# Pair sums on rows 0 to 63 and the tail pass on rows 64 to 111, in tiles of 64 rows

## The chip, the cores and the metric

The kernel runs on one core of a Trainium2 chip. The metric is the device time of one execution in microseconds (us). Engines are named as in the profile: PE (TensorE, matmuls), PEld (its weight loads), DVE (VectorE), ACT (ScalarE), POOL (GpSimd) and SP (SyncE). L272 is line 272 of the kernel's file.

## The reference

512 samples each look up 32 embeddings of 32 numbers. Two layers of a compressed interaction network follow, and then three dense layers.

```
e   = stack([tbl_f[ids[:, f]] for f in 32 fields], axis=1)      # 512 x 32 x 32
for W in (filter_0, filter_1):                                   # 1024 x 128, 4096 x 128
    z    = einsum('bhd,bmd->bhmd', e, prev)                      # prev is e at first, then cur
    cur  = relu(einsum('bpd,pn->bnd', z.reshape(b, h * m, d), W))
out = sum over d of both layers' cur                             # 512 x 256
h   = relu([out, dense_ctx] @ W_top1 + b_top1)
h   = relu(h @ W_top2 + b_top2)
y   = h @ W_top3
```

## The kernel before

The samples form four tiles of 128. For one tile, four of the 32 embedding dimensions are one group of work, so there are 32 groups of 4 x 128 columns. All matmuls of the loop have 512 moving columns, one PSUM bank.

Layer 1 works on squares of sums: a product of two fields comes from the square of their sum, and the filter is arranged to fit. For a group, the embeddings are split into a high and a low part and their squares' remainders, called the tail, likewise. They are written to `xn`, PE turns them (`turn`, L264), and ACT copies the result to `xt` (`evacuate`, L458). `xt` has 112 rows: 0 to 31 are the high parts of the 32 fields, 32 to 63 the low parts, and 64 to 111 the tail in three blocks of 16. Four **pair sums** (`pair_sums`, L272) multiply `xt` by `pick`, a matrix of zeros and ones whose rows 64 to 111 are zero, into the bank `ps_u`. ACT squares each bank (L463) and copies its high part to `z_hi` (L467), and DVE makes the low part `z_lo` (L607). The **tail pass** (`tail_layer1`, L278) multiplies the same 112 rows of `xt` by `w0t_r`, whose rows 0 to 63 are zero, and opens the sum in the bank `ps_c1`. Four times three **pair passes** (`pairs_layer1`, L283, L284, L286) complete it. ACT and DVE then make `c1_hi` (L471), `c1_lo` (L612) and the running sum `s1` (`add_s1`, L620 or L623), which raises `c1_free`.

Layer 2 is the bulk: for each of a group's four dimensions, eight banks of three product passes each (`products_bank`, L292, L293, L296). ACT scales half of these banks by the embeddings into `prod` (L489), which POOL adds up (L197, L200, L205), and DVE multiplies and adds the other half (L676).

The order on PE is written out by hand. A group has 16 steps s. Each step issues one bank for ACT (`act_bank`), then whatever of the next group is due, then one bank for DVE (`dve_bank`) that belongs to the chunk two before. Due are pair sum 0, 1, 2, 3 at s = 0, 3, 6, 9, the pair passes 0 to 3 at s = 4, 7, 10, 13 with the tail pass ahead of the first, and the turn of the group after at s = 12. Engines meet through semaphores: a pair sum waits for the bank that DVE has read (`low_squared`), the tail pass for `c1_free`. DVE also folds the features of a finished tile of samples (L650, L654) in the second group of each later tile.

POOL starts with the gathers of the embeddings, one indirect DMA for each field of a tile (L188): 32 for tile 0, the first 12 for tile 1, and the others spread over the groups. PE's warm-up (L392) waits for the first 28 gathers of tile 0. Before the loop, the pair sums, the tail pass and the pair passes of group 0 run in a row. After the loop the dense layers follow: L348 contracts over 16 rows, L349, L350 and L359 over 128, for three tiles of samples at once (384 columns) and then for the last tile (128 columns).

Of the kernel before, what the change touches and what calls it, by code (L numbers as in the profile page):

```python
# [9 lines left out]
P = 128  # L10
# [15 lines left out]
ROWS = 2 * FIELDS + 3 * TAIL  # L26
TAIL_AT, TAIL_LO_AT = 2 * FIELDS, 3 * FIELDS
# [12 lines left out]
SUMS_AT = {0: 0, 3: 1, 6: 2, 9: 3}  # L40
L1_AT = {4: 0, 7: 1, 10: 2, 13: 3}
# [6 lines left out]
FIRST_GATHERS = 12  # L48
# [10 lines left out]
def gathers_at(g, c):  # L59

    spread = [(1, f) for f in range(FIRST_GATHERS, FIELDS)]
    early = D_GROUP * 5
    step = D_GROUP * g + c
    if step < early:
        return spread[step * len(spread) // early:(step + 1) * len(spread) // early]
    step -= early
    t, f = 2 + step // FIELDS, step % FIELDS
    return [(t, f)] if t < TILES else []

def cin_tower(nc, dense, ids, tables, w_top1, b_top1, w_top2, b_top2, w_top3, w0_a, w0_b, w1, out):
# [3 lines left out]
    with ExitStack() as ctx:  # L75
        def sb(name, shape, dt=f32):
            return ctx.enter_context(nc.sbuf_tensor("sb_" + name, shape, dt))

        def sem(name):
            return ctx.enter_context(nc.semaphore(name))  # L80

        ids_sb = sb("ids", [P, TILES, FIELDS], i32)
        emb = sb("emb", [P, TILES, FIELDS, DIM])
        xn = sb("xn", [P, 2, D_GROUP, ROWS], f32r)
        tail_raw = sb("tail_raw", [P, 2, D_GROUP, TAIL])
        xt = sb("xt", [P, 2, D_GROUP * P], f32r)
# [11 lines left out]
        w0t_r = sb("w0t_r", [P, MAPS], f32r)  # L98
# [3 lines left out]
        pick = sb("pick", [P, KQ, P], f32r)  # L102
# [34 lines left out]
        ps_c1, ps_u, ps_act, ps_dve = banks[0], banks[1], banks[2:2 + ACT_RING], banks[2 + ACT_RING:]  # L137

        ids_in, w0_in, w1_in, mlp_in = map(sem, ("ids_in", "w0_in", "w1_in", "mlp_in"))
        gathered = [sem(f"gathered_{t}") for t in range(TILES)]  # L140
        most_gathered = sem("most_gathered")
        ident_steps, pick_steps, pick_turned, pick_ready = map(sem, ("ident_steps", "pick_steps", "pick_turned", "pick_ready"))
        w0_steps, diag_summed, w0_ready = map(sem, ("w0_steps", "diag_summed", "w0_ready"))
        w1_hi_ready, lo_staged, w1_lo_ready = map(sem, ("w1_hi_ready", "lo_staged", "w1_lo_ready"))
# [14 lines left out]
        def sums_bank(n, kq):  # L159

            return ps_act[kq - 1] if n == 0 and kq else ps_u
# [22 lines left out]
        @block.gpsimd  # L184
        def _(pool):
            def gather(t, f):
                landed = most_gathered if t == 0 and f < WARM_AFTER else gathered[t]
                nc.gpsimd.indirect_dma_start(  # L188
                    out=emb[:, t, f, :], out_offset=None, in_=tables[f],
                    in_offset=bass.IndirectOffsetOnAxis(ap=ids_sb[:, t, f:f + 1], axis=0)).then_inc(landed, 16)  # L190

            def add_products(chunk):

                pool.wait_ge(products, STEPS_CHUNK * (chunk + 1))
                first = chunk % 2 * STEPS_CHUNK
                both = prod[:, first:first + STEPS_CHUNK, :].rearrange("p k n -> p (k n)")
                nc.gpsimd.tensor_tensor(out=gpair[:, :], in0=both[:, 0:2 * BANK], in1=both[:, 2 * BANK:4 * BANK],  # L197
                                        op=ALU.add).then_inc(sums, 1)
                pool.wait_ge(sums, SUM_STEPS * chunk + 1)
                nc.gpsimd.tensor_tensor(out=gsum[:, :], in0=gpair[:, 0:BANK], in1=gpair[:, BANK:2 * BANK],  # L200
                                        op=ALU.add).then_inc(sums, 1)
                pool.wait_ge(sums, SUM_STEPS * chunk + 2)
                if chunk >= FOLD_RING:
                    pool.wait_ge(stt_done, STT_CHUNK * (chunk - FOLD_RING) + 2)
                nc.gpsimd.tensor_tensor(out=gfold[:, chunk % FOLD_RING, :], in0=gsum[:, 0:BANK // 2],  # L205
                                        in1=gsum[:, BANK // 2:BANK], op=ALU.add).then_inc(sums, 1)

            def x_rows(n):
                t, d0 = n // GROUPS_TILE, D_GROUP * (n % GROUPS_TILE)
                return emb[:, t, :, d0:d0 + D_GROUP].rearrange("p f d -> p d f")  # L210

            def make_tail(n):
                if n % GROUPS_TILE == 0:
                    pool.wait_ge(gathered[n // GROUPS_TILE], 16 * FIELDS)
                if n >= 4:
                    pool.wait_ge(staged, 2 * (n - 3))
                else:
                    pool.wait_ge(staged_first, 2 * (n - 1))
                rows = x_rows(n)
                nc.gpsimd.tensor_tensor(out=tail_raw[:, n % 2, :, :], in0=rows[:, :, 0:TAIL], in1=rows[:, :, TAIL:2 * TAIL],  # L220
                                        op=ALU.mult).then_inc(tail_made, 1)

            def x_low_part(n):
                pool.wait_ge(x_high, n + 1)
                nc.gpsimd.tensor_tensor(out=xn[:, n % 2, :, X_LO], in0=x_rows(n), in1=xn[:, n % 2, :, X_HI].bitcast(f32),
                                        op=ALU.subtract).then_inc(staged, 1)

            def tail_low_part(n):
                pool.wait_ge(tail_high, n + 1)
                nc.gpsimd.tensor_tensor(out=xn[:, n % 2, :, T_LO], in0=tail_raw[:, n % 2, :, :],  # L230
                                        in1=xn[:, n % 2, :, TAIL_AT:TAIL_AT + TAIL].bitcast(f32),
                                        op=ALU.subtract).then_inc(staged, 1)

            nc.gpsimd.memset(ident[:, :], 0.0).then_inc(ident_steps, 1)
            pool.wait_ge(ident_steps, 1)
            nc.gpsimd.affine_select(out=ident[:, :], in_=ident[:, :], compare_op=ALU.not_equal, fill=1.0, base=0,
                                    pattern=[[-1, P]], channel_multiplier=1).then_inc(ident_steps, 1)
            pool.wait_ge(ids_in, 16)
            for f in range(FIELDS):
                gather(0, f)  # L240
            for f in range(FIRST_GATHERS):
                gather(1, f)
            for g in range(GROUPS):
                for c in range(D_GROUP):
                    for t, f in gathers_at(g, c):
                        gather(t, f)
                    if c == 0 and g + 2 < GROUPS:
                        make_tail(g + 2)
                        x_low_part(g + 2)
                    if c == 1 and g + 2 < GROUPS:  # L250
                        tail_low_part(g + 2)
                    add_products(D_GROUP * g + c)

        @block.tensor
        def _(pe):
# [11 lines left out]
            def pair_sums(n, kq):  # L267
                if kq == 0:
                    pe.wait_ge(evacuated, n + 1)
                elif n >= 1:  # L270
                    pe.wait_ge(low_squared, KQ * n + kq)
                nc.tensor.matmul(sums_bank(n, kq)[:, :], pick[0:ROWS, kq, :], xt[0:ROWS, n % 2, :],  # L272
                                 start=True, stop=True).then_inc(summed, 1)

            def tail_layer1(n):
                if n >= 1:
                    pe.wait_ge(c1_free, n)
                nc.tensor.matmul(ps_c1[:, :], w0t_r[0:ROWS, :], xt[0:ROWS, n % 2, :], start=True, stop=False)  # L278

            def pairs_layer1(n, kq):  # L280
                low = z_lo[:, (KQ * n + kq) % Z_LO_RING, :]
# [16 lines left out]
            def act_bank(chunk, i):  # L298
                k = STEPS_CHUNK * chunk + i
                if k >= ACT_RING:  # L300
                    pe.wait_ge(products, k + 1 - ACT_RING)
                products_bank(chunk, 2 * i, ps_act[k % ACT_RING], act_full)
# [7 lines left out]
            def group(g):  # L310
                pe.wait_ge(hi_ready, g + 1)
                for s in range(STEPS):
                    chunk, i = D_GROUP * g + s // STEPS_CHUNK, s % STEPS_CHUNK
                    act_bank(chunk, i)
                    if g + 1 < GROUPS:
                        if s in SUMS_AT:
                            pair_sums(g + 1, SUMS_AT[s])
                        if s in L1_AT:
                            if L1_AT[s] == 0:
                                tail_layer1(g + 1)  # L320
                            pairs_layer1(g + 1, L1_AT[s])
                    if g + 2 < GROUPS and s == TURN_AT:
                        turn(g + 2)
                    if g == GROUPS - 1 and s == TURN_AT:
                        turn_features(EARLY, ps_c1)
                    if chunk >= BEHIND:
                        dve_bank(chunk - BEHIND, i)
# [66 lines left out]
            for kq in range(KQ):  # L394
                pair_sums(0, kq)
            tail_layer1(0)
            for kq in range(KQ):
                pairs_layer1(0, kq)
# [345 lines left out]
```

## Time and profile before

| what | us |
|---|---|
| median of three runs | 926.73 (924.47 to 926.83) |
| the profiled execution, its own time | 926.38 |
| its span, first to last instruction | 924.6 |
| PE busy | 875.9 |
| PEld busy | 707.8 |
| ACT busy | 768.6 |
| DVE busy | 755.5 |
| POOL busy | 737.5 |

The span is what the trace covers; the execution's own time is a little longer. Busy times of engines overlap each other, so they don't add up to the span. PE's matmuls are pipelined: a matmul of 512 columns is recorded with 0.39 us, but the next one starts 0.23 us after it, so the distance between starts is the measure of what PE can do. The weight load of a matmul is a record of its own (PEld) and usually lies beside the matmul before.

### The profile page before, as it was taken

The page shows a single profiled execution, that of the slowest core. Times are in us where ns is not written, and L with a number is a line of the kernel's source. Part 1 is how long each engine was busy: PE and PEld are TensorE (multiplying, and loading weights), DVE is VectorE, ACT ScalarE, POOL GpSimd, SP SyncE. Part 2 cuts the span into 40 slices and gives each one's busy share as a digit, 9 for nine tenths or more (in the row PEclk, how much of TensorE's full clock was granted, in tenths as well). Part 3 has the DMA queues.
Part 4 walks back from the last instruction along what each step waited for, and adds up shares of the span by engine and source line. Part 5 has one row for each costly group of instructions (what it writes and reads, how often), then busy time and mean ns, then how long its engine had stood idle before and what let it go on. Part 6 is the DMA issues. An engine that isn't in the chain of part 4 may idle for free.

```text
span 924.6 us, 14304 instructions
## 1 busy us (share of the span) xinstructions
PE 875.9 (95%) x3868; PEld 707.8 (77%) x3868; DVE 755.5 (82%) x2366; ACT 768.6 (83%) x2460; POOL 737.5 (80%) x608
## 2 busy tenths in 40 slices
PE   1279999999999999999999999999999999999999
PEld 0157888888888788888888778888888878888865
DVE  4028888888888988888888988888888998888891
ACT  2179988998898889889988889899898888988852
POOL 6779888988888889888888888877777777777660
PEclk9999999999999999999999999999999999999999
DMA  6000000000000000000000000000000000000000
GB/s 177 13 11 3 4 3 4 4 4 3 4 3 4 2 4 4 4 3 4 2 4 4 3 4 3 4 3 1 2 1 0 1 1 1 1 0 1 1 1 0
DMA packets 9337, 6.87 MB, mean 7 GB/s; under 512 B 4279, under 2 KB 7959, under 8 KB 9256
## 3 DMA queue, kind: packets, MB, share of 16 engines
q0 software_dynamic: 4096, 2.11, 1.5%
q1 hardware_dynamic: 4002, 3.28, 1.3%
q8 instruction: 30, 0.49, 0.2%
q10 hardware_dynamic: 1158, 0.57, 0.2%
q14 instruction: 51, 0.42, 0.1%
HBM read 5.95 MB, written 0.00 MB: 6 GB/s over the span
## 4 chain that ended last, share of the span: by engine, by line
PE 87%; DVE 5%; POOL 3%; issue 2%; ACT 2%; DMA 1%; ACTq 0%
PE bank L292 24%; PE bank L296 23%; PE bank L293 23%; POOL sb_emb L188 3%; PE bank L272 3%; PE bank L286 3%; PE bank L283 3%; PE bank L284 3%; DVE sb_acc L676 3%; PE bank L264 1%; DVE sb_w0m L654 1%; ACT sb_prod L489 1%; PE bank L359 1%; PE bank L278 1%; PE bank L349 1%
## 5 line engine op out<-in xcount | busy, mean ns | idle before, releaser
L489 ACT ACTIVATE sb_prod<-bank,sb_emb 128x128 f32<-128x128 f32 x2048 | 576.6, 376 | 86.5 <-PE bank L296 84.2
L676 DVE SCALAR_TENSOR_TENSOR sb_acc<-bank,sb_emb,sb_acc 128x128 f32<-128x128 f32 x1792 | 502.4, 341 | 46.8 <-PE bank L296 46.5
L292 PE MATMUL bank<-sb_w_hi,sb_c_hi 128*128 128x512 f32 x1024 | 403.5, 394 | 2.6 <-DVE sb_acc L676 1.7
L296 PE MATMUL bank<-sb_w_hi,sb_c_lo 128*128 128x512 f32 x1024 | 399.6, 390 | 0.0
L293 PE MATMUL bank<-sb_w_lo,sb_c_hi 128*128 128x512 f32 x1024 | 399.4, 390 | 0.0
L197 POOL TENSOR_TENSOR sb_gpair<-sb_prod 128x1024 f32<-128x1024 f32 x128 | 307.5, 2402 | 109.8 <-ACT sb_prod L489 109.8
L292 PEld LDWEIGHTS bank<-sb_w_hi,sb_c_hi 128*128 128x128 f32 x1024 | 192.5, 188 | 46.4 <-DVE sb_acc L676 6.3
L296 PEld LDWEIGHTS bank<-sb_w_hi,sb_c_lo 128*128 128x128 f32 x1024 | 192.2, 188 | 41.7 <-DVE sb_c_lo L612 0.4
L293 PEld LDWEIGHTS bank<-sb_w_lo,sb_c_hi 128*128 128x128 f32 x1024 | 192.6, 188 | 39.5
L200 POOL TENSOR_TENSOR sb_gsum<-sb_gpair 128x512 f32<-128x512 f32 x128 | 175.8, 1374 | 10.0
L188 POOL DMA_INDIRECT sb_emb<-tbl,sb_ids x128 | 123.2, 962 | 28.2 <-issue 15.5
L607 DVE TENSOR_TENSOR sb_z_lo<-bank,sb_z_hi 128x512 fp32r<-128x512 f32 x128 | 88.3, 690 | 37.9 <-ACT sb_z_hi L467 37.0
L205 POOL TENSOR_TENSOR sb_gfold<-sb_gsum 128x256 f32<-128x256 f32 x128 | 94.8, 741 | 10.0
L676 DVE SCALAR_TENSOR_TENSOR sb_acc<-bank,sb_emb,sb_gfold 128x128 f32<-128x128 f32 x256 | 77.9, 345 | 23.1 <-PE bank L296 21.9
L463 ACT ACTIVATE bank<-bank 128x512 f32<-128x512 f32 x128 | 80.5, 629 | 0.6 <-PE bank L272 0.6
L467 ACT ACTIVATE sb_z_hi<-bank 128x512 fp32r<-128x512 f32 x128 | 76.6, 599 | 4.1
L272 PE MATMUL bank<-sb_xt,sb_pick 112*128 112x512 f32 x128 | 50.8, 401 | 4.2 <-DVE sb_z_lo L607 3.5
L286 PE MATMUL bank<-sb_z_lo,sb_w0q_hi 128*128 128x512 f32 x128 | 50.7, 396 | 1.8 <-DVE sb_z_lo L607 1.8
L283 PE MATMUL bank<-sb_z_hi,sb_w0q_hi 128*128 128x512 f32 x128 | 50.7, 396 | 0.4 <-ACT sb_z_hi L467 0.4
L284 PE MATMUL bank<-sb_z_hi,sb_w0q_lo 128*128 128x512 f32 x128 | 50.5, 394 | 0.0
L272 PEld LDWEIGHTS bank<-sb_xt,sb_pick 112*128 112x128 f32 x128 | 23.9, 188 | 11.6 <-DVE sb_z_lo L607 6.1
L286 PEld LDWEIGHTS bank<-sb_z_lo,sb_w0q_hi 128*128 128x128 f32 x128 | 24.4, 191 | 7.6 <-DVE sb_z_lo L607 2.3
(78 smaller groups left out, 396.6 us busy)
## 6 DMA issues: line engine op xcount, KB each, us to landing
sb_emb<-tbl,sb_ids POOLq DMA_INDIRECT x128, 2.4
sb_wt<-W_top SPq DMA_DIRECT2D x2, 512.0 KB
sb_w0m<-w_a ACTq DMA_DIRECT2D x1, 256.0 KB
sb_w0m_b<-w_b ACTq DMA_DIRECT2D x1, 256.0 KB
sb_ids<-ids SPq DMA_DIRECT2D x1, 64.0 KB, 3.0
sb_wt_d<-W_top SPq DMA_DIRECT2D x1, 32.0 KB
sb_dense<-dense_ctx SPq DMA_DIRECT2D x1, 32.0 KB
sb_w0t<-w_a ACTq DMA_DIRECT2D x1, 24.0 KB
```

The lines of the kernel that those rows point to most:

```text
L188: nc.gpsimd.indirect_dma_start(out=emb[:, t, f, :], out_offset=None, in_=tables[f], in_offset=bass.IndirectOffsetOnAxis(ap=ids_sb[:, t, f: ...
L197: nc.gpsimd.tensor_tensor(out=gpair[:, :], in0=both[:, 0:2 * BANK], in1=both[:, 2 * BANK:4 * BANK], op=ALU.add).then_inc(sums, 1)
L200: nc.gpsimd.tensor_tensor(out=gsum[:, :], in0=gpair[:, 0:BANK], in1=gpair[:, BANK:2 * BANK], op=ALU.add).then_inc(sums, 1)
L205: nc.gpsimd.tensor_tensor(out=gfold[:, chunk % FOLD_RING, :], in0=gsum[:, 0:BANK // 2], in1=gsum[:, BANK // 2:BANK], op=ALU.add).then_inc( ...
L272: nc.tensor.matmul(sums_bank(n, kq)[:, :], pick[0:ROWS, kq, :], xt[0:ROWS, n % 2, :], start=True, stop=True).then_inc(summed, 1)
L286: nc.tensor.matmul(ps_c1[:, :], w0q_hi[:, kq, :], low, start=False, stop=kq == KQ - 1).then_inc(l1_steps, 1)
L292: nc.tensor.matmul(bank[:, :], hi, w1_hi[:, cols], start=True, stop=False)
L293: nc.tensor.matmul(bank[:, :], hi, w1_lo[:, cols], start=False, stop=False)
L296: nc.tensor.matmul(bank[:, :], lo, w1_hi[:, cols], start=False, stop=True).then_inc(full, 1)
L489: last_product = nc.scalar.activation(prod[:, k % PROD_RING, cols], bank[:, cols], ACT.Copy, scale=emb[:, t, h, d0 + c:d0 + c + 1])
L607: nc.vector.tensor_tensor(out=z_lo[:, k % Z_LO_RING, :], in0=bank[:, :], in1=z_hi[:, kq, :].bitcast(f32), op=ALU.subtract).then_inc(low_sq ...
L676: nc.vector.scalar_tensor_tensor(out=so_far, in0=bank[:, j * MAPS:(j + 1) * MAPS], scalar=emb[:, t, h, d:d + 1], in1=before, op0=ALU.mult, ...
```

## The change

The tail pass moves from s = 4 to s = 3, right behind pair sum 1. On POOL, the first gather of tile 1 is preceded by a gather of its first 64 samples alone, and is itself issued after the other eleven and a wait for that half.

```
+            nc.gpsimd.indirect_dma_start(
+                out=emb[0:P // 2, 1, 0, :], out_offset=None, in_=tables[0],
+                in_offset=bass.IndirectOffsetOnAxis(ap=ids_sb[0:P // 2, 1, 0:1], axis=0)).then_inc(half_gathered, 16)
-            for f in range(FIRST_GATHERS):
+            for f in range(1, FIRST_GATHERS):
                 gather(1, f)
+            pool.wait_ge(half_gathered, 16)
+            gather(1, 0)
...
-                nc.tensor.matmul(sums_bank(n, kq)[:, :], pick[0:ROWS, kq, :], xt[0:ROWS, n % 2, :],
+                nc.tensor.matmul(sums_bank(n, kq)[:, :], pick[0:TAIL_AT, kq, :], xt[0:TAIL_AT, n % 2, :],
...
-                nc.tensor.matmul(ps_c1[:, :], w0t_r[0:ROWS, :], xt[0:ROWS, n % 2, :], start=True, stop=False)
+                nc.tensor.matmul(ps_c1[:, :], w0t_r[TAIL_AT:ROWS, :], xt[TAIL_AT:ROWS, n % 2, :], start=True, stop=False)
...
                         if s in SUMS_AT:
                             pair_sums(g + 1, SUMS_AT[s])
+                            if SUMS_AT[s] == 1:
+                                tail_layer1(g + 1)
                         if s in L1_AT:
-                            if L1_AT[s] == 0:
-                                tail_layer1(g + 1)
                             pairs_layer1(g + 1, L1_AT[s])
```

## Rows read from the trace of the kernel before

**Rows 1.** The page: busy time of PE, and the chain that ended last.
```profile
PE 875.9 (95%) x3868; PEld 707.8 (77%) x3868; DVE 755.5 (82%) x2366; ACT 768.6 (83%) x2460; POOL 737.5 (80%) x608
PE 87%; DVE 5%; POOL 3%; issue 2%; ACT 2%; DMA 1%; ACTq 0%
PE bank L292 24%; PE bank L296 23%; PE bank L293 23%; POOL sb_emb L188 3%; PE bank L272 3%; PE bank L286 3%; PE bank L283 3%; PE bank L284 3%; DVE sb_acc L676 3%; PE bank L264 1%; DVE sb_w0m L654 1%; ACT sb_prod L489 1%; PE bank L359 1%; PE bank L278 1%; PE bank L349 1%
```

**Rows 2.** PE's timeline (start, duration); busy PE, PEld, DVE, ACT, POOL in a stretch.
```profile
270.89 0.40 PE L278 MATMUL bank<-sb_xt,sb_w0t_r 112*128 112x512 f32 x1
...
295.18 0.19 PEld L272 LDWEIGHTS bank<-sb_xt,sb_pick 112*128 112x128 f32 x1
295.40 0.40 PE L272 MATMUL bank<-sb_xt,sb_pick 112*128 112x512 f32 x1
...
295.63 0.40 PE L292 MATMUL bank<-sb_w_hi,sb_c_hi 128*128 128x512 f32 x1
...
297.01 0.40 PE L278 MATMUL bank<-sb_xt,sb_w0t_r 112*128 112x512 f32 x1
...
324.86 0.40 PE L278 MATMUL bank<-sb_xt,sb_w0t_r 112*128 112x512 f32 x1
...
200.00:226.00 26.00, 26.00 (x118) 21.41 (x118) 22.61 (x73) 23.45 (x76) 22.99 (x20) 1.00 0.02 4
```

**Rows 3.** Waits of PE: 100 to 880 us, then two of the whole run.
```profile
PE bank L292 <- DVE sb_acc L676: 1.7, 3, 0.6
PE bank L272 <- DVE sb_z_lo L607: 1.7, 3, 0.6
...
PE bank L272 <- DVE sb_z_lo L607: 3.5, 6, 0.8
PE bank L272 <- ACT sb_xt L458: 0.7, 1, 0.7
```

**Rows 4.** Timeline of PE and of PEld in the dense layers after the loop.
```profile
902.07 0.91 PE L348 MATMUL bank<-sb_dense_t,sb_wt_d 16*128 16x384 f32 x2
902.90 0.91 PE L349 MATMUL bank<-sb_f,sb_wt 128*128 128x384 f32 x2
903.65 0.81 PE L350 MATMUL bank<-sb_f,sb_wt 128*128 128x384 f32 x2
904.39 0.91 PE L348 MATMUL bank<-sb_dense_t,sb_wt_d 16*128 16x384 f32 x2
...
908.95 5.32 PE L359 MATMUL bank<-sb_w_raw,sb_wt 128*128 128x384 f32 x16
914.11 0.27 PE L335 MATMUL bank<-sb_ident,sb_w0m 128*128 128x128 f32 x1
...
915.69 0.48 PE L348 MATMUL bank<-sb_dense_t,sb_wt_d 16*128 16x128 f32 x2
...
916.75 0.48 PE L348 MATMUL bank<-sb_dense_t,sb_wt_d 16*128 16x128 f32 x2
...
919.82 2.00 PE L359 MATMUL bank<-sb_w_raw,sb_wt 128*128 128x128 f32 x16
...
902.06 0.29 PEld L348 LDWEIGHTS bank<-sb_dense_t,sb_wt_d 16*128 16x128 f32 x2 [0.55 <-issue]
902.90 0.30 PEld L349 LDWEIGHTS bank<-sb_f,sb_wt 128*128 128x128 f32 x2 [0.55 <-issue]
```

**Rows 5.** Timeline of PE: a product pass after a wait, and the next.
```profile
892.64 0.50 PE L292 MATMUL bank<-sb_w_hi,sb_c_hi 128*128 128x512 f32 x1
892.97 0.39 PE L293 MATMUL bank<-sb_w_lo,sb_c_hi 128*128 128x512 f32 x1
```

**Rows 6.** Timelines of DVE and POOL.
```profile
291.63 0.68 DVE L623 SCALAR_TENSOR_TENSOR sb_s<-bank,sb_s 128x512 f32<-128x512 f32 x1
...
59.65 0.94 POOL L188 DMA_INDIRECT sb_emb<-tbl,sb_ids  x1 [0.30 <-issue]
...
64.24 2.38 POOL L197 TENSOR_TENSOR sb_gpair<-sb_prod 128x1024 f32<-128x1024 f32 x1 [2.58 <-ACT sb_prod L489]
```

More of the change, by code:

```diff
@@ L140, in cin_tower @@
         gathered = [sem(f"gathered_{t}") for t in range(TILES)]
-        most_gathered = sem("most_gathered")
+        most_gathered, half_gathered = sem("most_gathered"), sem("half_gathered")
         ident_steps, pick_steps, pick_turned, pick_ready = map(sem, ("ident_steps", "pick_steps", "pick_turned", "pick_ready"))
```

## The prediction

> **What bounds the kernel now.** I read the page first, engine shares and then the chain. PE is busy 95% of the span, and 87% of the chain that ended last lies on PE, most of it on the three product passes L292, L293 and L296 [rows 1]. A busy PE is modelled, so the starts have to confirm it. In the timeline of a steady group the starts are 0.23 us apart: the pair sum L272 starts at 295.40, the pass after it at 295.63. The load of the pair sum's own weights begins at 295.18, a whole slot before its matmul, so loads are hidden [rows 2]. From one tail pass (L278) to the same one of the next group it is 297.01 - 270.89 = 26.12 us [rows 2]. A group issues 96 product passes, 4 pair sums, 1 tail and 12 pair passes: 113 slots of 0.23 us make 26.0 us, with four short turns beside them. So a steady group is PE's stream of starts and nothing else. In 26.00 us of such a stretch ACT is busy 23.45, POOL 22.99 and DVE 22.61 [rows 2]: they have 2.5 us and more to spare.
>
> PE's waits confirm it: between 100 and 880 us it waited only 1.7 us for L676 and 1.7 us for L607, three times each [rows 3]. Those are the groups after a fold of features (L650, L654) on DVE; such a group is 324.86 - 297.01 = 27.85 us long [rows 2], 1.73 us longer. Over the whole run L272 waited 3.5 us for L607 in six waits [rows 3]; the other three, 1.8 us, are in the first group. So what the change adds to or takes from PE's slots in the loop moves the end one for one, outside those four groups.
>
> **What 64 rows cost on PE.** Today every matmul of the loop contracts over 112 or 128 rows, so none of them changes the array's division. After the change each pair sum is a 64-row tile between passes of 128 rows: into the tile and back, four times a group. The loop shows no such turn, but the end of this very trace does: L348 contracts over 16 rows, between L349 and L350 with 128. There the starts of one block are 902.07 (L348), 902.90 (L349), 903.65 (L350) and 904.39 (the next L348): 2.32 us for six matmuls of 384 columns [rows 4]. The plain stream of the same width, L359, takes (914.11 - 908.95) / 16 = 0.3225 us each [rows 4], six of them 1.935. So one way in and back costs 2.32 - 1.935 = 0.385 us. In the narrow blocks of 128 columns it is 916.75 - 915.69 = 1.06 us, against six times (2.00 - 0.27) / 15 = 0.115, thus 0.37 us [rows 4], where 0.27 is a single matmul of that width.
>
> The weight rows tell what it is made of: PEld stands idle 0.55 us before L348 and 0.55 us before L349, put down to issue, and both loads start with their matmul (902.06 and 902.07; 902.90 twice) instead of a slot ahead [rows 4]. An exposed load has a price in the loop's own form too: after a stall L292 lasts 0.50 instead of 0.39, and the next pass starts 892.97 - 892.64 = 0.33 us later instead of 0.23 [rows 5], so 0.10 us. The 0.385 us is then two exposed loads (0.20) and two gaps of nearly 0.10 in which the array empties. The Trainium skill, TensorEngine Tiling (Array Packing), Key Properties, says that a change of tiling mode, though not of the tile alone, drains the array, which speaks against this change. The trace agrees, with 0.385 us for two such changes.
>
> I take 0.385 us a round trip, from the wide blocks, nearest to the loop's 512 columns. Bounds: below, 0.20, the exposed loads alone; above, if the next load must also wait for the recorded end of the matmul before (0.39 - 0.23 = 0.16 us, [rows 2]), 2 x (0.16 + 0.10) = 0.52.
>
> **The tail pass.** It leaves its slot at s = 4 and stands right behind pair sum 1, in the other half of the rows and another bank. It needs no turn of its own. If it runs beside the pair sum, its slot of 0.23 us goes, and at most its own load, 0.10 us, stays behind the first load: I take 0.10 (bounds 0 and the whole 0.23). The Trainium skill, TensorE: Matmul & The Clock Gate, Part 3, puts matmuls in different row groups some 4 ns apart with their loads overlapped; by that the tail costs nothing and my sum falls by about 3 us; no row of this trace shows two such matmuls. Its new wait for c1_free is covered: L623 of this group starts at 291.63 and lasts 0.68, ending 3.1 us before the pair sum 1 at 295.40 [rows 2, 6]. Without that cover dve_bank's passes would queue behind it on PE.
>
> **Sum for the loop.** A group gets 4 x 0.385 = 1.54, less 0.23, plus 0.10: 1.41 us, to about 27.5 us, still over ACT's 23.45. With 31 groups that prepare a next one: 43.7 us. Off it goes what was a wait anyway: in the three groups after a fold 1.41 of the 1.73 us each, 4.2 in all, and in the first group some 1.1 of its 1.8 us; together 5.3 (bounds 0 and 7.0). That leaves 38.4 us. The pair sums and tail before the loop are one more round trip, ahead of which PE waits 0.7 us for L458 anyway [rows 3], and behind it the pair passes are held by ACT's squares, so I cost it at nothing (0.4 us if uncovered). The mask rows 64 to 111 that are no longer read by a pair sum were zeros of pick, and PE's slots have the same length for 112 and 128 rows [rows 2]: fewer rows by themselves save nothing.
>
> **The gathers.** POOL gets one more indirect DMA, half a gather, and gather (1, 0) moves behind the other eleven with a wait for the half. A gather takes 0.94 us and 0.30 of issue before it, about 1.25 [rows 6], so all of POOL's work behind it comes 1.25 us later. The half is issued eleven gathers, 13.7 us, before its wait, so the wait costs nothing. The cover: POOL then idled 2.58 us for ACT before its first L197 at 64.24 [rows 6]. Queued behind the waiting POOL is the staging of group 2, which PE turns only at s = 12. The warm-up needs only gathers issued earlier. Cost nothing; uncovered 1.25 us once, and the wait as long as a gather takes to land.
>
> The profiled execution took 926.38 us, 1.8 more than its span of 924.6 and 0.35 below the median of 926.73. 926.4 + 38.4 = 964.8: **965 us**, 4% slower. With 0.37 a round trip and a free tail it is 31 x 1.25 - 5.3 = 33.5 (960); with a serial tail 31 x 1.54 - 5.3 = 42.4 (969). Its own range is 957 to 972.
>
> **Rivals.**
> 1. Only the loads are exposed, the array needn't empty: 4 x 0.20 - 0.13 = 0.67 a group, 20.8 in all, less some 4 absorbed: 943 us. For it: 0.10 is the one price shown in the loop's form [rows 5]. Against: L348's blocks show almost twice that.
> 2. A deeper emptying, 0.52 a trip: 4 x 0.52 - 0.13 = 1.95, 60.5, less 6: 981 us. For it: a matmul of 512 columns is recorded 0.16 us past its slot. Against: L348 starts 0.42 us after the second L350, before that one's recorded end (0.81 - 0.32 = 0.49 us after its start, [rows 4]).
> 3. Faster: a 64-row tile is loaded and started a slot ahead like any other, so no turn costs anything and the tail's slot vanishes: 28 plain groups x 0.23 = 6.4 us, the three after a fold staying bound by DVE: 920 us. It decides if a round trip costs less than 0.23 / 4 = 0.06 us. For it: the halves are different rows of the array, and the loop's loads are hidden today [rows 2]. Against: both idle loads at L348 [rows 4]. The Trainium skill, TensorE: Matmul & The Clock Gate, Part 2, step 1, lets a weight load pass the running matmuls where the row groups don't conflict or the load goes to a second, background set of weights, by which this rival would win; the loop's hidden loads agree with it, those at L348 don't.
> 4. The change doesn't do what it says: 64 rows run as the 112 did and the tail takes its turn: 926 us. Against: 16 rows already behave differently from 112.
>
> **How the numbers follow.** Forecast 0.62, rival 1 0.13, rival 2 0.08, rival 3 0.12, rival 4 0.05. Something over 0.3% (2.8 us, about what a measurement of this kernel can tell) slower: the first three cases, 0.83. Within it: 0.05; faster: 0.12. The range must leave out at most 0.2: from 940 to 982 holds the forecast and rivals 1 and 2.
>
> **What would show it.** Right: the loads of L272 and of the pass behind it start with their matmuls and PEld is idle before both; L272 to the next L292 about 0.33 instead of 0.23, the pass before L272 to L272 also; L278 starts 0.1 us or less after L272; steady groups of about 27.5 us; groups after a fold nearly as long as the others; the waits in [rows 3] smaller; POOL's first L197 at its old time. Wrong: loads a slot ahead as before (rival 3), groups of 26.8 us (rival 1) or 28.1 (rival 2), L278 0.23 us after L272, or a new PE wait for L623.

## The result

The changed kernel takes 962.78 us (median of four runs, 962.58 to 962.99), the kernel before 926.51 beside it. The ratio is 1.0397, 95% interval 1.0384 to 1.041: 36.3 us slower, where 38.4 was forecast. Five lines were added above the pair sums, so L272 of before is L277 now, L278 is L283, L292 is L297, L296 is L301, L607 is L612 and L676 is L681.

The page of the changed kernel: busy time, the chain by engine, and the groups of the pair sum's matmul and weight load (busy, mean ns of one, idle before it and what ended that). The last line is the same load on the page of the kernel before.

```profile
PE 913.8 (95%) x3868; PEld 691.6 (72%) x3868; DVE 746.8 (78%) x2366; ACT 771.3 (80%) x2460; POOL 743.9 (77%) x609
...
PE 88%; DVE 5%; POOL 3%; issue 2%; ACT 2%; DMA 1%
...
L277 PE MATMUL bank<-sb_xt,sb_pick 64*128 64x512 f32 x128 | 62.9, 495 | 3.9 <-DVE sb_z_lo L612 3.2
L277 PEld LDWEIGHTS bank<-sb_xt,sb_pick 64*128 64x128 f32 x128 | 23.3, 183 | 48.2 <-issue 41.5
...
L272 PEld LDWEIGHTS bank<-sb_xt,sb_pick 112*128 112x128 f32 x128 | 23.9, 188 | 11.6 <-DVE sb_z_lo L607 6.1
```

PE is busy 95% of the span as before and holds 88% of the chain, where it held 87% [rows 1]: the bound has not moved. What has grown is the idle time of PEld ahead of the pair sums' loads, from 11.6 to 48.2 us. Of that, 41.5 is put down to issue, which means that the profile shows nothing that the load waited for.

The timeline of PE and PEld around pair sum 2 of a steady group in the changed kernel (start, duration), and the tail passes of three groups in a row:

```profile
311.01 0.39 PE L301 MATMUL bank<-sb_w_hi,sb_c_lo 128*128 128x512 f32 x1
311.32 0.50 PE L277 MATMUL bank<-sb_xt,sb_pick 64*128 64x512 f32 x1
311.75 0.50 PE L297 MATMUL bank<-sb_w_hi,sb_c_hi 128*128 128x512 f32 x1
312.09 0.39 PE L298 MATMUL bank<-sb_w_lo,sb_c_hi 128*128 128x512 f32 x1
...
313.45 0.39 PE L289 MATMUL bank<-sb_z_hi,sb_w0q_lo 128*128 128x512 f32 x1
...
311.32 0.18 PEld L277 LDWEIGHTS bank<-sb_xt,sb_pick 64*128 64x128 f32 x1 [0.35 <-issue]
311.75 0.19 PEld L297 LDWEIGHTS bank<-sb_w_hi,sb_c_hi 128*128 128x128 f32 x1 [0.24 <-issue]
...
278.52 0.50 PE L283 MATMUL bank<-sb_xt,sb_w0t_r 48*128 48x512 f32 x1
...
305.91 0.50 PE L277 MATMUL bank<-sb_xt,sb_pick 64*128 64x512 f32 x1
305.91 0.50 PE L283 MATMUL bank<-sb_xt,sb_w0t_r 48*128 48x512 f32 x1
...
334.42 0.50 PE L283 MATMUL bank<-sb_xt,sb_w0t_r 48*128 48x512 f32 x1
```

Where [rows 2] shows starts 0.23 us apart and the load a slot ahead, the pair sum now starts 0.31 us after the pass before it, the next pass 0.43 us after the pair sum, and the one behind that 0.34 us later; both loads start with their own matmuls. It is the picture of L348 [rows 4] inside the loop. The tail pass starts in the same hundredth as pair sum 1 and takes no slot. A steady group is 305.91 - 278.52 = 27.39 us long, 1.27 more than 26.12 [rows 2]. The next group, which holds the folds, is 334.42 - 305.91 = 28.51, only 0.66 more than 27.85 [rows 2].

### The profile page after: what moved, and what is told of

The parts are those of the page before. It is cut to its first block, busy times and chain, and to the rows that moved or that the text cites. A ratio compares the mean times of both kernels' runs of the same rounds, so it can differ in the third digit from the quotient of the medians.

```text
span 960.8 us, 14305 instructions
## 1 busy us (share of the span) xinstructions
PE 913.8 (95%) x3868; PEld 691.6 (72%) x3868; DVE 746.8 (78%) x2366; ACT 771.3 (80%) x2460; POOL 743.9 (77%) x609
## 4 chain that ended last, share of the span: by engine, by line
PE 88%; DVE 5%; POOL 3%; issue 2%; ACT 2%; DMA 1%
PE bank L297 25%; PE bank L301 23%; PE bank L298 23%; PE bank L277 5%; PE bank L291 3%; PE bank L288 3%; PE bank L289 3%; DVE sb_acc L681 3%; POOL sb_emb L188 3%; PE bank L269 1%; DVE sb_w0m L659 1%; ACT sb_prod L494 1%; PE bank L364 1%; PE bank L397 1%; PE bank L354 1%
## 5 line engine op out<-in xcount | busy, mean ns | idle before, releaser
L681 DVE SCALAR_TENSOR_TENSOR sb_acc<-bank,sb_emb,sb_acc 128x128 f32<-128x128 f32 x1792 | 503.3, 344 | 99.5 <-PE bank L301 99.4
L297 PE MATMUL bank<-sb_w_hi,sb_c_hi 128*128 128x512 f32 x1024 | 415.7, 406 | 1.5 <-DVE sb_acc L681 0.5
L197 POOL TENSOR_TENSOR sb_gpair<-sb_prod 128x1024 f32<-128x1024 f32 x128 | 306.7, 2396 | 139.6 <-ACT sb_prod L494 139.4
L301 PE MATMUL bank<-sb_w_hi,sb_c_lo 128*128 128x512 f32 x1024 | 399.2, 390 | 0.0
L297 PEld LDWEIGHTS bank<-sb_w_hi,sb_c_hi 128*128 128x128 f32 x1024 | 192.0, 188 | 70.2 <-DVE sb_acc L681 34.1
L301 PEld LDWEIGHTS bank<-sb_w_hi,sb_c_lo 128*128 128x128 f32 x1024 | 192.2, 188 | 41.2 <-DVE sb_c_lo L617 0.4
L200 POOL TENSOR_TENSOR sb_gsum<-sb_gpair 128x512 f32<-128x512 f32 x128 | 182.5, 1426 | 10.0
L681 DVE SCALAR_TENSOR_TENSOR sb_acc<-bank,sb_emb,sb_gfold 128x128 f32<-128x128 f32 x256 | 78.0, 346 | 41.6 <-PE bank L301 41.5
L612 DVE TENSOR_TENSOR sb_z_lo<-bank,sb_z_hi 128x512 fp32r<-128x512 f32 x128 | 87.3, 682 | 11.6 <-ACT sb_z_hi L472 10.7
L277 PE MATMUL bank<-sb_xt,sb_pick 64*128 64x512 f32 x128 | 62.9, 495 | 3.9 <-DVE sb_z_lo L612 3.2
L277 PEld LDWEIGHTS bank<-sb_xt,sb_pick 64*128 64x128 f32 x128 | 23.3, 183 | 48.2 <-issue 41.5
```

The source lines that it names most:

```text
L277: nc.tensor.matmul(sums_bank(n, kq)[:, :], pick[0:TAIL_AT, kq, :], xt[0:TAIL_AT, n % 2, :], start=True, stop=True).then_inc(summed, 1)
L297: nc.tensor.matmul(bank[:, :], hi, w1_hi[:, cols], start=True, stop=False)
L301: nc.tensor.matmul(bank[:, :], lo, w1_hi[:, cols], start=False, stop=True).then_inc(full, 1)
L612: nc.vector.tensor_tensor(out=z_lo[:, k % Z_LO_RING, :], in0=bank[:, :], in1=z_hi[:, kq, :].bitcast(f32), op=ALU.subtract).then_inc(low_sq ...
L681: nc.vector.scalar_tensor_tensor(out=so_far, in0=bank[:, j * MAPS:(j + 1) * MAPS], scalar=emb[:, t, h, d:d + 1], in1=before, op0=ALU.mult, ...
```

## Experiments

**The theory.** Turning the array from 128 rows to a tile and back costs PE some 0.375 us a round trip, called a trip from here on: the group grew by 1.27 us although it has a slot of 0.23 less, so four trips cost 1.50. Rivals: the price belongs to each matmul that runs in a tile; or the tail's new place and the gathers have a part in it. All changes of time below are against runs of the kernel before on the same chip, 925.99 to 926.11 us.

**All rows, new order.** The diff against the changed kernel:

```
-  pick[0:TAIL_AT, kq, :], xt[0:TAIL_AT, n % 2, :]
+  pick[0:ROWS, kq, :], xt[0:ROWS, n % 2, :]
...
-  w0t_r[TAIL_AT:ROWS, :], xt[TAIL_AT:ROWS, n % 2, :]
+  w0t_r[0:ROWS, :], xt[0:ROWS, n % 2, :]
```

> The changed kernel with all 112 rows in pair sums and tail pass; the tail's new place and the gathers stay. Switch theory: a way from 128 rows into a tile of 64 and back costs 0.375 us of PE, four times a group, and nothing else of the change costs: 926.5 us, within 1. Rival (the tail's new place or the gathers cost part of it): above 929, up to 962.8.

926.33 us, ratio 1.0004 (0.9994 to 1.0013). The new order and the extra gather alone cost nothing beyond this interval, about 1 us each way; the loss comes with the rows.

**Pair sums alone in tiles.** The diff against the kernel before:

```
-  pick[0:ROWS, kq, :], xt[0:ROWS, n % 2, :]
+  pick[0:TAIL_AT, kq, :], xt[0:TAIL_AT, n % 2, :]
```

> The kernel before with only the pair sums cut to rows 0 to 63; the tail pass keeps 112 rows, its place and its slot. Switch theory: four round trips and no slot saved, 31 x 4 x 0.375 = 46.5 less some 3 absorbed: 970 us, slower than the whole change by the tail's 0.23 us a group. Rival (each matmul in a tile pays the same, 36.3 / 155 = 0.234 us): 124 of them, 29 us: 955.

969.55 us, ratio 1.0473 (1.0455 to 1.049). It is slower than the whole change, as the theory has it. Two tail passes, a steady group apart, in the timeline of PE:

```profile
282.40 0.40 PE L278 MATMUL bank<-sb_xt,sb_w0t_r 112*128 112x512 f32 x1
...
310.01 0.40 PE L278 MATMUL bank<-sb_xt,sb_w0t_r 112*128 112x512 f32 x1
```

27.61 - 26.12 = 1.49 us for four trips, 0.373 each. Against the whole change's 27.39 it is 0.22 us more, a whole slot: beside a pair sum the tail is free.

**Tail alone in a tile.** The changed kernel with 112 rows in the pair sums (the first line pair of the first diff above).

> The changed kernel with all 112 rows in the pair sums; only the tail pass is a tile, behind pair sum 1. Switch theory: one round trip a group, 31 x 0.375 = 11.6 less up to 1: 937 to 938 us. Rival (each matmul in a tile pays 0.234): 933.8.

938.75 us, ratio 1.014 (1.0123 to 1.0157), a little above both. The timeline of PE around the tail, and the tail of the group before:

```profile
272.38 0.50 PE L283 MATMUL bank<-sb_xt,sb_w0t_r 48*128 48x512 f32 x1
...
298.61 0.39 PE L277 MATMUL bank<-sb_xt,sb_pick 112*128 112x512 f32 x1
298.93 0.50 PE L283 MATMUL bank<-sb_xt,sb_w0t_r 48*128 48x512 f32 x1
299.37 0.50 PE L297 MATMUL bank<-sb_w_hi,sb_c_hi 128*128 128x512 f32 x1
299.71 0.40 PE L298 MATMUL bank<-sb_w_lo,sb_c_hi 128*128 128x512 f32 x1
```

The group is 298.93 - 272.38 = 26.55 us long, 0.43 over 26.12. That rules out the rival of 0.234 for each matmul in a tile. A single trip adds 0.43 to its group where four add 0.373 each, but the turns themselves hardly differ. The three distances of this trip make 299.71 - 298.61 = 1.10 us, those around pair sum 2 of the changed kernel 312.09 - 311.01 = 1.08. Over three plain slots, 0.68, that is 0.42 and 0.40.

So 0.373 is a net figure. Behind a pair sum of 112 rows in the kernel before, the next four distances are 0.233, 0.237, 0.233 and 0.230 us (means of 87 pair sums between 100 and 870 us), 0.026 more in all than four plain slots of 0.227. Behind the trip of a pair sum of 64 rows the slots are plain, 0.226 to 0.227 (84 pair sums of the changed kernel away from the tail). A pair sum that becomes a tile thus pays 0.40 and gives 0.026 back. Here the pair sums keep 112 rows and give nothing back. Why the slots behind a pair sum of 112 rows are longer, no run shows.

**Each pair sum twice.** The diff against the changed kernel:

```
+  nc.tensor.matmul(sums_bank(n, kq)[:, :], pick[0:TAIL_AT, kq, :], xt[0:TAIL_AT, n % 2, :],
+                   start=True, stop=True)
   nc.tensor.matmul(sums_bank(n, kq)[:, :], pick[0:TAIL_AT, kq, :], xt[0:TAIL_AT, n % 2, :],
                    start=True, stop=True).then_inc(summed, 1)
```

> The changed kernel with each pair sum issued twice in a row, the second over the first. Switch theory: the second stays in the tile and costs its slot of 0.227 us, 124 x 0.227 = 28.1: 991 us. Rival (each matmul in a tile pays): 124 x (0.227 + 0.234) = 57: 1020 us; with a full exposed load and emptying each, 124 x 0.6 = 75: 1037.

992.25 us, ratio 1.0713 (1.0695 to 1.0731). That is close to 991 and far from the rival's 1020: the price is that of the turn, not of running in a tile. The timeline of one pair (the second sum is L279 here, the passes L299 and L300), with PEld:

```profile
310.06 0.39 PE L303 MATMUL bank<-sb_w_hi,sb_c_lo 128*128 128x512 f32 x1
310.38 0.49 PE L277 MATMUL bank<-sb_xt,sb_pick 64*128 64x512 f32 x1
310.72 0.39 PE L279 MATMUL bank<-sb_xt,sb_pick 64*128 64x512 f32 x1
311.04 0.50 PE L299 MATMUL bank<-sb_w_hi,sb_c_hi 128*128 128x512 f32 x1
311.38 0.40 PE L300 MATMUL bank<-sb_w_lo,sb_c_hi 128*128 128x512 f32 x1
...
310.38 0.18 PEld L277 LDWEIGHTS bank<-sb_xt,sb_pick 64*128 64x128 f32 x1 [0.35 <-issue]
310.49 0.19 PEld L279 LDWEIGHTS bank<-sb_xt,sb_pick 64*128 64x128 f32 x1
```

The load of the second sum starts 0.11 us behind the first one, while the first sum runs: within the tile loads are hidden again. The distances 0.32, 0.34, 0.32 and 0.34 show the parts of a trip, against slots of 0.23: on each side 0.09 us before the load starts, and 0.11 of an exposed load by which the next start is late.

**A tile of 32 rows.** The diff against the kernel before; the low parts of the fields are left out of the sums:

```
-  pick[0:ROWS, kq, :], xt[0:ROWS, n % 2, :]
+  pick[0:FIELDS, kq, :], xt[0:FIELDS, n % 2, :]
```

> As the run with the pair sums alone in tiles, but each on rows 0 to 31, a tile of 32 rows (the low parts of the fields are left out of the sums, so the output is not the reference's). Switch theory: the price is that of the change of division, whatever the tile: 969.6 us, within 2. Rival (the price follows the rows that are emptied or refilled): half the price saved or added, 948 or 991.

972.88 us, ratio 1.0504 (1.0488 to 1.052): 3.3 us more than with 64 rows, outside the 2 that I allowed, and far from the rival's 948 or 991. Two tail passes of its timeline, a steady group apart:

```profile
283.39 0.40 PE L278 MATMUL bank<-sb_xt,sb_w0t_r 112*128 112x512 f32 x1
...
311.10 0.40 PE L278 MATMUL bank<-sb_xt,sb_w0t_r 112*128 112x512 f32 x1
```

27.71 - 26.12 = 1.59 us, 0.40 a trip against 0.373. The timeline around one of the pair sums of that group shows where the 0.025 us lie:

```profile
286.81 0.39 PE L296 MATMUL bank<-sb_w_hi,sb_c_lo 128*128 128x512 f32 x1
287.13 0.50 PE L272 MATMUL bank<-sb_xt,sb_pick 32*128 32x512 f32 x1
287.56 0.50 PE L292 MATMUL bank<-sb_w_hi,sb_c_hi 128*128 128x512 f32 x1
287.89 0.39 PE L293 MATMUL bank<-sb_w_lo,sb_c_hi 128*128 128x512 f32 x1
...
289.28 0.39 PE L284 MATMUL bank<-sb_z_hi,sb_w0q_lo 128*128 128x512 f32 x1
```

The three distances of the trip are 287.89 - 286.81 = 1.08 us, as with 64 rows: the turn is no dearer. The six slots behind it take 289.28 - 287.89 = 1.39 us, where six in the changed kernel take 313.45 - 312.09 = 1.36. So the slots behind a pair sum of 32 rows are longer again, as behind one of 112 rows (0.023 in all, mean of 82 pair sums), and nothing is given back. The cause stays open.

**The cheapest form: one trip.** The diff against the changed kernel:

```
+  rows = slice(0, TAIL_AT if kq == 1 else ROWS)
-  nc.tensor.matmul(sums_bank(n, kq)[:, :], pick[0:TAIL_AT, kq, :], xt[0:TAIL_AT, n % 2, :],
+  nc.tensor.matmul(sums_bank(n, kq)[:, :], pick[rows, kq, :], xt[rows, n % 2, :],
```

> The changed kernel with only pair sum 1 on rows 0 to 63, beside the tail pass; pair sums 0, 2 and 3 keep 112 rows. This is the cheapest form of the change: one round trip a group pays for one slot saved. Switch theory: 0.375 to 0.43 us a trip less 0.23, 0.15 to 0.20 a group, 31 groups: 4.5 to 6 us over the kernel before, 931 to 932. Rival (a pair side by side is worth its trip): 926 or less.

930.75 us, ratio 1.0055 (1.0041 to 1.0069), 4.7 us over the 926.05 beside it. Even where one trip buys a whole slot, the trip costs more than the slot. The rival, 926 or less, lies outside the interval, though the difference is only 0.55%.

**Folds spread over two groups.** The prediction read that the groups with folds are bound by DVE and would swallow some of the loss. This diff puts two fold steps into each of two groups, in the kernel before and in the changed one:

```
-  if g > GROUPS_TILE and g % GROUPS_TILE == 1 and s in FOLD_AT:
-      fold_tile(t - 1, FOLD_AT[s])
+  if g > GROUPS_TILE and g % GROUPS_TILE in (1, 2) and FOLD_AT.get(s, 2) < 2:
+      fold_tile(t - 1, FOLD_AT[s] + 2 * (g % GROUPS_TILE - 1))
```

> The kernel before with the four fold steps of a tile spread over two groups on DVE, two in each, at steps 4 and 11. If the 1.73 us that each of the three fold groups is longer come from DVE's folds crowding: 3 x 1.73 = 5.2 less, 921 us. Rival (the folds cost DVE's wait wherever they stand): 926, no change.

921.25 us, ratio 0.9949 (0.9935 to 0.9963): faster than both kernels. The group that was 27.85 us long, from tail pass to tail pass in its timeline, and PE's waits for L607 in the whole run:

```profile
297.62 0.40 PE L278 MATMUL bank<-sb_xt,sb_w0t_r 112*128 112x512 f32 x1
...
323.74 0.40 PE L278 MATMUL bank<-sb_xt,sb_w0t_r 112*128 112x512 f32 x1
...
PE bank L272 <- DVE sb_z_lo L607: 1.8, 3, 0.8
```

It is 26.12 us now, as any other, and of the six waits [rows 3] the three of the first group are left.

> The changed kernel with the same spread of the folds. If the tiles' loss in the fold groups was partly hidden in DVE's waits, the spread gives the changed kernel 3 x (28.51 - 27.39) = 3.4 us, not the 5.2 of the kernel before: 959.4 us. Rival (nothing was absorbed there): 5.2 less, 957.6.

959.96 us, ratio 1.0369 (1.0355 to 1.0383), against 1.0397 of the changed kernel. Over the kernel before on the same chip that is 33.9 us instead of 36.3, so the edit saves 2.4 us here, beside 4.9 in the kernel before. A part of the loss was therefore hidden in those groups. The times put it at some 2.5 us, but each of the two ratios is known to about 1.3 us only; the lengths of the groups, further down, give 1.8, where I had put 4.2.

## Why the prediction was right, and where a term was off

The direction, the bound and the mechanism were right. Of the sum's terms, the tail was put 3.1 us too high and the trips 31 x 4 x 0.01 = 1.2 too high, while 2.1 us too much was taken off for waits. These errors partly cancel, so that the total came within some 2 us is partly luck.

**The bound.** Right. The changed kernel's steady groups are PE's starts too, and ACT, busy 771.3 of 960.8 us, has room as said.

**The round trip.** The main term was 0.385 us from L348; the loop shows 0.373, which is 0.40 less the 0.026 that a pair sum of 112 rows had cost behind it. Its make-up was right as well: an exposed load and a gap on each side, with PEld idle 0.35 us and 0.24 us. The distances named as signs did not fit that make-up: 0.33 was named on either side of the pair sum, and 0.31 and 0.43 were measured, since behind the sum the exposed load and the gap of the way back add up. That one could read the price in advance rests on one place, the eight dense blocks after the loop where 16 rows follow 128. The Trainium skill, TensorEngine Tiling (Array Packing), Key Properties, says that a change of tiling mode drains the array and a change of the tile alone does not; the sums issued twice and the tail beside pair sum 1 agree: within a mode the next load runs beside the matmul and the other half starts at once, and only at the turns do the starts lie 0.31 and 0.43 us apart. Rivals 1 and 2, with 0.20 and 0.52 a trip, fall by the same number. Rival 4 (nothing changes) falls by the time itself and by the tail's start beside pair sum 1.

**The tail.** Mis-sized: 0.10 us left of its slot was forecast, 0.00 was measured (both start at 305.91), so the sum was 3 us too high there. The Trainium skill, TensorE: Matmul & The Clock Gate, Part 3, puts such starts some 4 ns apart, which the trace bears out within its hundredth of a microsecond.

**What waits would swallow.** Mis-sized the other way. The loop's full price is 31 x (4 x 0.375 - 0.23) = 39.4 us, and the span grew by 960.8 - 924.6 = 36.2, so 3.2 are missing and not 5.3. The three fold groups took 3 x (1.27 - 0.66) = 1.8, not 4.2. The first group took 1.0, close to the 1.1 forecast: from the start of its product passes to the last of the pair sums issued among them it is 70.47 - 57.24 = 13.23 us before and 70.15 - 56.91 = 13.24 after, although three trips and the way into a fourth lie in it. The rest, 0.33, is that these passes start earlier in the changed kernel's profile, at 56.91; over all ten profiles that start varies from 56.91 to 57.97, so this is chance.

The timeline of DVE and PE in a fold group, before and after, says why so little was swallowed there (L654 and L659 are the last fold, the first PE line is pair sum 0):

```profile
317.19 0.40 PE L272 MATMUL bank<-sb_xt,sb_pick 112*128 112x512 f32 x1
317.39 2.41 DVE L654 TENSOR_TENSOR sb_w0m<-sb_s_half 128x128 f32<-128x128 f32 x1
...
323.12 0.50 PE L272 MATMUL bank<-sb_xt,sb_pick 112*128 112x512 f32 x1 [0.56 <-DVE sb_z_lo L607]
323.46 0.40 PE L292 MATMUL bank<-sb_w_hi,sb_c_hi 128*128 128x512 f32 x1
```

```profile
328.59 0.50 PE L277 MATMUL bank<-sb_xt,sb_pick 64*128 64x512 f32 x1
328.72 2.38 DVE L659 TENSOR_TENSOR sb_w0m<-sb_s_half 128x128 f32<-128x128 f32 x1
...
332.19 0.50 PE L297 MATMUL bank<-sb_w_hi,sb_c_hi 128*128 128x512 f32 x1 [0.18 <-DVE sb_acc L681]
...
334.42 0.50 PE L277 MATMUL bank<-sb_xt,sb_pick 64*128 64x512 f32 x1 [0.57 <-DVE sb_z_lo L612]
```

From the last fold to pair sum 1 it is 5.73 us before and 5.70 after: that stretch is DVE's alone. Only what PE loses inside it is hidden, which is the trip of pair sum 0 and the way into pair sum 1: from pair sum 0 to pair sum 1 the group goes from 5.93 to 5.83 us, where a steady group goes from 4.34 to 4.71, so 0.47 of the 0.61 is hidden there. The rest lies right behind: before, pair sum 1 starts after a stall and the next pass 0.34 us later, so an exposed load was already paid. The other trips of the group lie outside. I had let the whole group's growth vanish in the wait.

**The gathers and the tail's place.** Right, by the first experiment. In the changed kernel POOL still waits for ACT before its first L197:

```profile
63.92 2.36 POOL L197 TENSOR_TENSOR sb_gpair<-sb_prod 128x1024 f32<-128x1024 f32 x1 [1.42 <-ACT sb_prod L494]
```

The idle 2.58 us [rows 6] shrank to 1.42, by about the one gather. **Rival 3** (a turn for nothing) is refuted by the pair sums alone: four trips a group without the tail beside them cost 43.6 us.

## What to carry to other kernels

Rows saved in a matmul saved no time here, and a tile among full-height matmuls cost two turns of the array. A trip of 0.37 us cost more than the slot of 0.23 that it could save, so a tile can pay only where each trip saves two slots or more; that is worked out from these two numbers, and no run here has such a case. Look for the price of a new operation anywhere in the trace, even in a stage that doesn't matter: the dense layers told it. A wait swallows only what is lost between its cause and its end, not what the whole stage loses.

## What the runs showed of the hardware

By the recorded starts, a matmul in the other half of the rows doesn't keep its place in the queue. In the kernel with each pair sum twice, the tail pass (L285) is issued behind both sums, but starts within 0.01 us of the first, in all 31 groups; ahead of the loop it is issued behind all eight sums and starts before the last three. The timeline of PE, ahead of the loop and in one group:

```profile
49.63 0.39 PE L277 MATMUL bank<-sb_xt,sb_pick 64*128 64x512 f32 x1
49.64 0.50 PE L285 MATMUL bank<-sb_xt,sb_w0t_r 48*128 48x512 f32 x1
49.86 0.39 PE L279 MATMUL bank<-sb_xt,sb_pick 64*128 64x512 f32 x1
50.09 0.39 PE L277 MATMUL bank<-sb_xt,sb_pick 64*128 64x512 f32 x1
50.33 0.39 PE L279 MATMUL bank<-sb_xt,sb_pick 64*128 64x512 f32 x1
...
286.97 0.49 PE L277 MATMUL bank<-sb_xt,sb_pick 64*128 64x512 f32 x1
286.98 0.49 PE L285 MATMUL bank<-sb_xt,sb_w0t_r 48*128 48x512 f32 x1
287.30 0.39 PE L279 MATMUL bank<-sb_xt,sb_pick 64*128 64x512 f32 x1
```

And a fold of 128 columns takes DVE 2.41 us at 317.39 beside POOL, but 0.29 us at 903.83, after the last of POOL's sums. The rows of the kernel before:

```profile
317.25 2.40 POOL L197 TENSOR_TENSOR sb_gpair<-sb_prod 128x1024 f32<-128x1024 f32 x1 [0.74 <-ACT sb_prod L489]
...
903.83 0.29 DVE L654 TENSOR_TENSOR sb_w0m<-sb_s_half 128x128 f32<-128x128 f32 x1
```

The slow fold ends at 319.80, just behind POOL's sum at 319.65. The Trainium skill, GPSIMD Engine Reference, Specifications, says that POOL shares its SBUF interfaces with VectorE and contends with instructions of two SBUF inputs, which L654 is; the trace agrees, with 2.1 us for this one instruction.
